# The last output product by column halves, and the ffn product in plain float32

### What does this kernel compute?

```python
x = x + self_attention(layernorm(x))        # 32 heads of 16, causal, rotary
h = layernorm(x)
q, k, v = rmsnorm(h, ln_weight) @ w_q.T, ctx @ w_k.T, ctx @ w_v.T   # 32 heads of 128
s = softmax(where(m, q @ k.T + position_bias, -inf)); s = where(m, s, 0)
x = x + h + (s @ v) @ w_out.T               # the cross-attention keeps h as its residual
h = layernorm(x)
x = x + h @ weight.T + bias + lora(h)       # weight 512 x 512, rank-16 adapter
```

### What does the change do?

- The output product of the last group goes into two other banks, one for each column half, with the transposes of the first half of the row placed between its parts.
- The residual is added to the bank of groups 0 to 6 ahead of it; behind each column half one addition of 256 columns is left.
- The transposed row is kept in plain float32 (`xT`), and the ffn product is taken as plain float32 matmuls, 8 of 256 columns in place of 24 split ones, first with the chunks 0 and 1 of the row, then with 2 and 3. The high and low parts of the ffn weight and of the row are gone.
- On VectorE the low part of the last output (`OTL`) stands between the two low parts of its weight.
- GpSimd's last addition into `wsum` stands behind all its low parts, not ahead of the last normalisation.

```diff
--- before.py
+++ after.py
@@ -75,6 +75,7 @@
         bSS = [bank[2], bank[3], bank[6], bank[7]]
         bSUM = bank[3]
         bOT, bOUT, bL = bank[5], bank[6], bank[7]
+        bLAST, bY = (bank[5], bank[1]), (bank[0], bank[2])
 
         acc = sb("acc", [P, D])
         row = sb("row", [P, D])
@@ -85,7 +86,6 @@
         ring = [sb(f"ring{i}", [P, WCOLS]) for i in range(RING)]
         WH = [sb(f"WH{i}", [P, WCOLS], F32R) for i in range(SETS)]
         WL = [sb(f"WL{i}", [P, WCOLS], F32R) for i in range(SETS)]
-        xTH, xTL = sb("xTH", [P, D], F32R), sb("xTL", [P, D], F32R)
         xT = sb("xT", [P, D])
         KT = sb("KT", [P, XH * P])
         V = sb("V", [P, XH * P])
@@ -130,7 +130,6 @@
         rx, rT, soT = (sb(n, [P, D], scope=sa) for n in ("rx", "rT", "soT"))
         sa.close()
 
-        FH, FL = WH[len(SPLITS) % SETS], WL[len(SPLITS) % SETS]
         ca = ExitStack()
         QT = [sb(f"QT{i}", [P, D], scope=ca) for i in range(2)]
         cP = [sb(f"cP{i}", [P, D], scope=ca) for i in range(2)]
@@ -175,8 +174,7 @@
         co, co_done, l_zero, l_hi, l_lo, l_mm, weff_done = (sem(n) for n in (
             "coef", "lora_scaled", "lora_zeroed", "lora_high", "lora_low", "lora_mm", "weff_done"))
         bias_add, f_y, f_o = sem("bias_added"), sem("ffn_mm"), sem("ffn_sum")
-        weff_hi, weff_lo = sem("weff_high"), sem("weff_low")
-        out_hi, out_lo = sem("out_high"), sem("out_low")
+        out_evac, c_half, c_res = sem("out_evacuated"), sem("c_out_of_columns"), sem("c_residual")
         ones_set, w_sum, f_sum, shift_done, f_shift = (sem(n) for n in (
             "ones_set", "weff_summed", "ffn_column_sums", "shift", "ffn_shifted"))
 
@@ -499,7 +497,7 @@
                 wait_low(pe, ("O", g), half)
                 for h in heads:
                     i = mm(bOUT[:], chunk(OTH[g % 2], h, P), chunk(L, h), start=False,
-                           stop=(g, h) == (GROUPS - 1, GH - 1))
+                           stop=(g, h) == (GROUPS - 2, GH - 1))
                 if half:
                     i.then_inc(c_out, 1)
 
@@ -531,33 +529,46 @@
             c_output(last - 1, 0)
             c_values(last)
             c_output(last - 1, 1)
-            c_output(last, 0)
-            c_output(last, 1)
-
-            for i, b in enumerate((bT, bank[7])):
-                pe.wait_ge(xn_done, 3 + i)
-                transposes(row[:, i * 2 * P:(i + 1) * 2 * P], b, 2, x_t)
-
+
+
+            H, L = split_of(("O", last))
+            for i, b in enumerate(bLAST):
+                c = slice(i * D // 2, (i + 1) * D // 2)
+                for h in range(GH):
+                    if i == 0 and h % 2 == 0:
+                        pe.wait_ge(c_ohi, GROUPS + h // 2)
+                        wait_high(pe, ("O", last), h // 2)
+                    mm(b[:, c], chunk(OTH[last % 2], h, P), chunk(H, h)[:, c], start=h == 0, stop=False)
+                for h in range(GH):
+                    if i == 0 and h % 2 == 0:
+                        pe.wait_ge(c_olo, GROUPS + h // 2)
+                    mm(b[:, c], chunk(OTL[last % 2], h, P), chunk(H, h)[:, c], start=False, stop=False)
+                if i == 1:
+                    pe.wait_ge(xn_done, 3)
+                    transposes(row[:, 0:2 * P], bT, 2, x_t)
+                for h in range(GH):
+                    if i == 0 and h % 2 == 0:
+                        wait_low(pe, ("O", last), h // 2)
+                    y = mm(b[:, c], chunk(OTH[last % 2], h, P), chunk(L, h)[:, c], start=False, stop=h == GH - 1)
+                y.then_inc(c_half, 1)
+
+            def ffn_product(rows):
+                pe.wait_ge(out_evac, rows + 1)
+                for i in range(2):
+                    c = slice(i * D // 2, (i + 1) * D // 2)
+                    for e in range(2 * rows, 2 * rows + 2):
+                        y = mm(bY[i][:, c], chunk(xT, e, P), chunk(ffn_w, e)[:, c], start=e == 0, stop=e == EC - 1)
+                    if rows:
+                        y.then_inc(f_y, 1)
+
+            ffn_product(0)
+            pe.wait_ge(xn_done, 4)
+            transposes(row[:, 2 * P:4 * P], bank[7], 2, x_t)
             pe.wait_ge(ones_set, 1)
             pe.wait_ge(w_sum, EC - 1)
             pe.wait_ge(c_add, GROUPS)
             mm(bSUM[:], ones[:], wsum, start=True, stop=True).then_inc(f_sum, 1)
-
-            for i in range(2):
-                c = slice(i * D // 2, (i + 1) * D // 2)
-                for e in range(EC):
-                    if i == 0 and e % 2 == 0:
-                        pe.wait_ge(out_hi, e // 2 + 1)
-                        pe.wait_ge(weff_hi, e // 2 + 1)
-                    mm(bP[i][:, c], chunk(xTH, e, P), chunk(FH, e)[:, c], start=e == 0, stop=False)
-                for e in range(EC):
-                    if i == 0 and e % 2 == 0:
-                        pe.wait_ge(out_lo, e // 2 + 1)
-                    mm(bP[i][:, c], chunk(xTL, e, P), chunk(FH, e)[:, c], start=False, stop=False)
-                pe.wait_ge(weff_lo, EC)
-                for e in range(EC):
-                    y = mm(bP[i][:, c], chunk(xTH, e, P), chunk(FL, e)[:, c], start=False, stop=e == EC - 1)
-                y.then_inc(f_y, 1)
+            ffn_product(1)
 
         @block.scalar
         def _(act):
@@ -671,15 +682,9 @@
             c_out_hi(GROUPS - 2)
             c_out_hi(GROUPS - 1)
 
-            act.wait_ge(weff_done, EC)
-            act.wait_ge(c_out, GROUPS - 2)
-            for i in range(2):
-                c = slice(2 * i * D, 2 * (i + 1) * D)
-                copy(FH[:, c], ffn_w[:, c]).then_inc(weff_hi, 1)
-
             for i, b in enumerate((bT, bank[7])):
                 act.wait_ge(x_t, 3 + i)
-                copy(xTH[:, 2 * i * P:2 * (i + 1) * P], b[:, 0:2 * P]).then_inc(out_hi, 1)
+                copy(xT[:, 2 * i * P:2 * (i + 1) * P], b[:, 0:2 * P]).then_inc(out_evac, 1)
 
         @block.vector
         def _(dve):
@@ -901,24 +906,19 @@
             lows("O", 6)
             c_out_lo(last - 1)
             c_probs_out(last)
-            lows("O", 7)
+            low(dve, v, ("O", 7), 0, w_lo_dve)
             c_out_lo(last)
-
-            for e in range(EC):
-                dve.wait_ge(weff_hi, e // 2 + 1)
-                v.tensor_tensor(chunk(FL, e), chunk(ffn_w, e), chunk(FH, e).bitcast(F32), ALU.subtract).then_inc(weff_lo, 1)
-
-
-            dve.wait_ge(c_out, GROUPS)
-            for i in range(2):
+            low(dve, v, ("O", 7), 2, w_lo_dve)
+
+            dve.wait_ge(c_out, GROUPS - 1)
+            v.tensor_tensor(acc[:], bOUT[:], acc[:], ALU.add).then_inc(c_res, 1)
+            dve.wait_ge(c_res, 1)
+            for i, b in enumerate(bLAST):
                 c = slice(i * D // 2, (i + 1) * D // 2)
-                v.tensor_tensor(row[:, c], bOUT[:, c], acc[:, c], ALU.add).then_inc(xn_done, 1)
+                dve.wait_ge(c_half, i + 1)
+                v.tensor_tensor(row[:, c], b[:, c], acc[:, c], ALU.add).then_inc(xn_done, 1)
             dve.wait_ge(xn_done, 4)
             stats(2, row)
-            for i, b in enumerate((bT, bank[7])):
-                c = slice(2 * i * P, 2 * (i + 1) * P)
-                dve.wait_ge(out_hi, i + 1)
-                v.tensor_tensor(xTL[:, c], b[:, 0:2 * P], xTH[:, c].bitcast(F32), ALU.subtract).then_inc(out_lo, 1)
             moments(2)
             dve.wait_ge(rstd_done, 3)
             v.tensor_scalar(shift[:], mv[:, 4:5], rstd[:, 2:3], -1.0, ALU.mult, ALU.mult).then_inc(shift_done, 1)
@@ -931,7 +931,7 @@
             for i in range(2):
                 c = slice(i * D // 2, (i + 1) * D // 2)
                 dve.wait_ge(f_y, i + 1)
-                v.scalar_tensor_tensor(out=acc[:, c], in0=bP[i][:, c], scalar=rstd[:, 2:3], in1=acc[:, c],
+                v.scalar_tensor_tensor(out=acc[:, c], in0=bY[i][:, c], scalar=rstd[:, 2:3], in1=acc[:, c],
                                        op0=ALU.mult, op1=ALU.add).then_inc(f_o, 1)
 
         @block.gpsimd
@@ -998,12 +998,15 @@
                     g_.memset(ones[:], 1.0).then_inc(ones_set, 1)
                 for w in late[g]:
                     lows(*w)
-                if EC < g + 1 < 2 * EC:
+                if EC < g + 1 < 2 * EC - 1:
 
                     e = g + 1 - EC
                     pool.wait_ge(weff_done, e + 1)
                     at_least(pool, w_sum, e - 1)
                     g_.tensor_tensor(wsum, chunk(ffn_w, 0) if e == 1 else wsum, chunk(ffn_w, e), ALU.add).then_inc(w_sum, 1)
+            pool.wait_ge(weff_done, EC)
+            pool.wait_ge(w_sum, EC - 2)
+            g_.tensor_tensor(wsum, wsum, chunk(ffn_w, EC - 1), ALU.add).then_inc(w_sum, 1)
             pool.wait_ge(s_bias, 16)
             pool.wait_ge(xn_done, 4)
             g_.tensor_tensor(acc[:], row[:], bias_b[:], ALU.add).then_inc(bias_add, 1)
```

### What does the profiler show before the change?

The page is one execution under the profiler, slowest core; times in us unless marked ns, Lnnn a source line. Parts: engine busy times, 40 slices in busy tenths (PEclk is TensorE's granted clock), DMA queues, the critical chain, the costliest instruction groups (busy, mean ns, idle before and its releaser), DMA issues.

```text
span 165.1 us, 2869 instructions; the slowest of 8 cores (163.9 to 165.1 us)
## 1 busy us (share of the span) xinstructions
PE 151.4 (92%) x1060; PEld 129.1 (78%) x1060; DVE 103.9 (63%) x169; ACT 77.1 (47%) x197; POOL 77.8 (47%) x69
## 2 busy tenths in 40 slices
PE   0289899999999999999999999999999999988973
PEld 0135799989699966798699999979899988867652
DVE  0402729668855470589920477786675798997973
ACT  3001258957936515019002519746272998661410
POOL 4200014060606140198950053967585699799540
PEclk9999999999999999999999999999999999999999
DMA  4899999999999999299998999999999960000001
GB/s 122 216 308 316 342 341 332 325 344 333 338 294 288 313 340 320 62 249 307 290 330 270 392 335 301 332 341 328 261 321 333 344 247 0 4 0 2 0 0 64
DMA packets 12654, 41.20 MB, mean 250 GB/s; under 512 B 1648, under 2 KB 2032, under 8 KB 12512
## 3 DMA queue, kind: packets, MB, share of 16 engines
q1 hardware_dynamic: 12640, 41.02, 77.2%
HBM read 40.75 MB, written 0.26 MB: 248 GB/s over the span
## 4 chain that ended last, share of the span: by engine, by line
PE 64%; DVE 14%; POOL 12%; DMA 4%; issue 3%; ACT 1%; SPq 0%; DVEq 0%; POOLq 0%; ACTq 0%
PE bank L329 31%; DVE WL L236 6%; PE bank L318 6%; POOL WL L236 5%; DMA ring<-in_wSQ 4%; PE bank L289 4%; PE bank L456 3%; POOL wsum L1006 3%; PE bank L308 3%; PE bank L482 2%; PE bank L301 2%; PE bank L304 2%; POOL cP L969 2%; DVE WL L909 2%; PE bank L495 1%
## 5 line engine op out<-in xcount | busy, mean ns | idle before, releaser
L236 POOL TENSOR_TENSOR WL<-ring,WH 128x512 fp32r<-128x512 f32 x32 | 47.3, 1501 | 44.5 <-ACT WH L565 44.5
L236 DVE TENSOR_TENSOR WL<-ring,WH 128x512 fp32r<-128x512 f32 x32 | 34.6, 1110 | 1.5 <-ACT WH L565 1.5
L565 ACT ACTIVATE WH<-ring 128x1024 fp32r<-128x1024 f32 x32 | 31.7, 1049 | 0.0
L329 PEld LDWEIGHTS bank<-cT,ring 128*128 128x128 f32 x256 | 29.3, 192 | 1.0 <-issue 0.8
L329 PE MATMUL bank<-cT,ring 128*128 128x128 f32 x256 | 30.1, 276 | 0.0
L329 PE MATMUL bank<-xT,ring 128*128 128x128 f32 x256 | 29.8, 275 | 0.0
L329 PEld LDWEIGHTS bank<-xT,ring 128*128 128x128 f32 x256 | 29.4, 192 | 0.6 <-DVE V L704 0.3
L969 POOL TENSOR_TENSOR cP<-cP,crec 128x512 f32<-128x512 f32 x8 | 8.8, 1096 | 21.3 <-DVE crec L853 21.3
L565 ACT ACTIVATE KT<-bank 128x512 f32<-128x512 f32 x8 | 4.8, 598 | 20.3 <-PE bank L329 20.2
L593 ACT ACTIVATE sP<-sP,smax 128x128 f32<-128x128 f32 x32 | 12.4, 390 | 2.7 <-DVE smax L716 2.6
L637 ACT ACTIVATE cP<-cP,cmax 128x128 f32<-128x128 f32 x32 | 12.4, 391 | 1.9 <-DVE cmax L845 1.8
(11 more groups left out here) (119 smaller groups left out, 233.1 us busy)
## 6 DMA issues: line engine op xcount, KB each, us to landing
ring<-in_wK SPq DMA_DIRECT2D x16, 512.0 KB, 13.9
ring<-in_wV SPq DMA_DIRECT2D x16, 512.0 KB, 13.1
ring<-in_wQ SPq DMA_DIRECT2D x16, 512.0 KB, 12.6
ring<-in_wO SPq DMA_DIRECT2D x16, 512.0 KB, 16.1
pb<-in_posbias SPq DMA_DIRECT2D x8, 256.0 KB, 13.0
ring<-in_wSQ SPq DMA_DIRECT2D x2, 512.0 KB, 7.5
ring<-in_wSO SPq DMA_DIRECT2D x2, 512.0 KB, 15.2
ffn_w<-in_ffn SPq DMA_DIRECT2D x1, 1024.0 KB, 19.1
```

What stands on the lines that cost most here:

```text
L236: e_.tensor_tensor(chunk(WL[j % SETS], e, n), chunk(r, e, n), chunk(WH[j % SETS], e, n).bitcast(F32), ALU.subtract)\
L329: i = mm(chunk(out, h, P), chunk(r, e)[:, h * P:(h + 1) * P], chunk(rhs, e, P), start=(e, h) == (0, 0), stop=(e, h) == (EC - 1, GH - 1))
L565: return nc.scalar.activation(dst, src, ACT.Copy)
```

### How long did it take before?

| what | us |
|---|---|
| median of 3 runs | 166.76 (lowest 166.56) |
| the profiled execution | 167.13 |
| span of its slowest core | 165.1 |
| PE busy in the span | 151.4 (92%) |
| DVE busy | 103.9 (63%) |
| POOL busy | 77.8 (47%) |
| ACT busy | 77.1 (47%) |
| PE busy between 154 and 158 us | 2.84 of 4.00 |
| PE busy between 146 and 150 us | 2.63 of 4.00 |

### What did the forecast say?

The prediction took TensorE's work and its two waits in the last 20 us as the bound. Gains 1.37 + 0.89 + 0.2 less costs 0.6 + 0.2 gave 1.7 us, perhaps 2: 164.9 us, range 163.7 to 166.3.

### Did it help?

The edit saved 0.74% of the run time.

Both kernels timed side by side: 166.0 us (median of 12) against 167.07 us before (median of 12), a ratio of 0.9926 with a 95% interval of 0.9911 to 0.9941. By this ratio the change makes the kernel 1.24 us faster (0.74% of 167.07). Executions in which a whole die was slowed for its full length are left out of all ratios (here three of the 12 before and two of the 12 after, and the medians of the others, 166.89 and 165.90 us, are 0.99 us apart), and where few are left, the text gives their number. So the gain is 1.0 to 1.2 us. The profiled execution after took 166.35 us, its slowest core 163.9 us.

A forecast was written before the change was run, and what follows sets the result against it.

The forecast's parts named there:

- The wait of 1.37 us ahead of the last transposes of probabilities: TensorE's idle time while GpSimd adds column sums, then normalises; moving the addition behind the low parts gives back 1.37 us.
- The wait for GpSimd's last low part: In the last stretch, 0.2 us allowed as lost to a wait for the last low part of GpSimd.
- The wait of 0.89 us for the row: TensorE's idle time before the output row's transposes, held by VectorE's ffn low parts; their removal gives back 0.89 us.
- the terms 0.89 + 0.2 - 0.6: At the tail: row wait gone 0.89 us, join of the transposes 0.2 us, less plain float32's extra 0.6 us.
- Plain float32 costs 0.6 us more: In the ffn product, eight plain matmuls of 256 columns take about 3.44 us against 2.82 us for 24 split ones.
- The ffn product in row halves: Half the ffn product runs before the second half row is there, hiding VectorE's and ScalarE's part; no separate size given.
- The sum: Over the last 20 us: 1.37 + 0.89 + 0.2 - 0.6 - 0.2, a gain of 1.7 us, perhaps 2.
- The other side: VectorE's or GpSimd's final chain ends after TensorE and small float32 products cost more: nearly all eaten, 167.2 us.

The follow-up runs named there:

- the new tail alone: The changed kernel with the last addition into wsum put back ahead of the last normalisation: 167.33 us, a ratio of 1.0026 to before.

### Why was the prediction right in its direction and range, and too large in its size?

The main cause of the measured gain of 1.0 to 1.2 us: two waits of TensorE stood one behind the other, each held by another engine, and the change removes the holder of each. GpSimd's column-sum addition of 1.77 us no longer stands ahead of the last normalisation, and VectorE no longer makes four low parts of the ffn weight, 2.83 us, ahead of the row addition. From GpSimd's fill of the ones to the last addition the kernel takes 18.2 us where it took 19.6. The addition moved alone gives 19.5 us, the new tail alone 19.4 us, and both together 18.2: alone they are worth 0.15 and 0.18 us, together 1.43 us. With the addition moved and the old tail kept, but the four low parts left out (and with them a part of the product), it is 18.0 us, so it is their absence that makes the new tail useful. The column halves of the output product and the residual added ahead were not tried by themselves.

| kernel | behind the fill, us | time against before |
|---|---|---|
| before | 19.62 | 1 |
| both parts (the change) | 18.19 | 0.9926 |
| addition moved, old tail | 19.47, or 20.98 on cores whose clock fell | 1.0094 |
| new tail, addition not moved | 19.44 | 1.0026 |
| addition moved, old tail, TensorE's idle time filled with six matmuls | 19.47 | 1.0030 |
| addition moved, old tail without ffn low parts | 17.99 | about 0.99, two executions only |
| both parts, ffn product in one piece | 18.67 | 0.9949 |
| both parts, without GpSimd's last low part | 17.50 | 0.9902 |

Point by point:

- **The wait of 1.37 us ahead of the last transposes of probabilities, given back by the earlier normalisation.** Half right. The transposes start 1.5 us sooner behind the fill (6.52 us before, 4.98 after). The prediction took this as a gain of its own. It is one only together with the new tail: the addition moved alone made the kernel slower, 168.47 us against 166.99, since VectorE's low parts of the ffn weight then took 4.01 us, TensorE sat idle for 2.00 us behind its output product, and on some cores its clock fell to half.
- **The wait for GpSimd's last low part, allowed at 0.2 us.** This is the term that was mis-sized. With that low part left out, and TensorE's work the same, the stretch is 0.69 us shorter. The prediction also took the four low parts to be as long as before. They take 6.36 us where they took 5.92. They do so in every kernel here that has the addition moved and makes all four, with the old tail too, and they take 5.92 us again where the addition was put back. So moving it gives 1.66 us at the normalisation and takes 0.44 us of that back in the low parts, which now run beside other work of VectorE; that this neighbour is the reason was not tested by itself.
- **The wait of 0.89 us for the row, gone.** Right. From the end of the output product to the last addition it took 5.57 us before (from 156.87, the start of the last two matmuls at 156.40 plus their 0.47, to 162.44) and 4.83 us after (156.32 to 161.15): 0.74 us less. Of this 0.22 us is the first transposes, which now run inside of the output product, so 0.52 us is left, where the terms 0.89 + 0.2 - 0.6 gave 0.5. So the shortfall lies ahead of this point. It is smaller than the 0.49 us by which the wait for GpSimd was undersized: the transposes of the probabilities came 1.54 us earlier and not 1.37, and a wait of 0.27 us for VectorE inside of the output product (at 154.41 us in the kernel before) is gone.
- **Plain float32 costs 0.6 us more.** Borne out by the rows: 1.74 us for four matmuls, so 3.48 us for eight, against 2.88 us for the 24 split ones (159.54 to 162.42 us in the kernel before).
- **The ffn product in row halves hides VectorE's and ScalarE's work on the second half row.** Right in kind, small in size: with the ffn product in one piece the stretch is 0.48 us longer.
- **The sum.** 1.7 to 2 us were worked out, 1.43 us came on the stretch and 1.0 to 1.2 us in the time. The forecast of 164.9 us lay 1.1 us under the measured 166.0, which is 0.3 us inside the upper end of the range; about 0.3 us of this is the reference itself, 167.07 us in the larger series against the 166.76 us it was worked from.
- **The other side.** It was feared that VectorE's or GpSimd's chain of statistics and bias would end behind TensorE. It does not: VectorE waits 0.55 us for TensorE's column sums (159.50 us in the timeline after), its next to last addition starts at 160.37 us behind the use of them, and the last waits 0.30 us for TensorE's product. The danger lay elsewhere, in one part of the change without the other.

### What carries over to other kernels?

When an engine waits twice in one stretch, for two others, neither wait is a gain of its own: find for each the queue that holds it, and ask what that queue will be held by once it is earlier. Judge the two removals together, since each alone may show nothing, or a loss, as here (0.15 and 0.18 us on the stretch, and a time that was up to 0.9% longer). Behind a removal the work of other engines overlaps anew and changes its length (four low parts took 4.01 us in place of 2.83), so an idle time that was harmless can grow until TensorE's clock falls.

### What did the runs show of the hardware?

- An idle time of 2.00 us of TensorE brought the granted clock to 0.5 on 3 of 8 cores of the profiled execution and on 14 of 48 in six timed ones, for the same program. Where it struck, the stretch took 1.5 us more. With 0.60 us of idle time none of 72 did, and with the 0.89 us of the kernel before none of 136 in 17 timed executions (mean clock 0.997 or more). Which cores it strikes, no run shows.
- The same subtraction of 128 x 512 on VectorE took 0.68 us alone and up to 1.78 us beside GpSimd's; four of them took 2.83 or 4.01 us according to what GpSimd did meanwhile. GpSimd's own four took 6.36 us, or 5.92 us 1.7 us later in the program. A tiny VectorE operation of 128 x 4 took 1.01 us beside GpSimd's low parts, and 0.23 us at other places of the same kernel.
- Behind a common point of the program the eight cores agree to 0.04 us (those whose clock fell among themselves), while their spans differ by 2 us (161.8 to 163.9 us after). A difference of 0.2 us can be read there from a single execution, where the times need many.
